# Row maxima of two heads in the two row halves of TensorE, and one head pair's near bias moved to GpSimd

**Profiler page.** How to read it: one execution, slowest core, us unless ns; L and a number is a source line. 1 busy time by engine, 2 the same in 40 slices (tenths; PEclk the granted TensorE clock), 3 DMA queues, 4 the chain that set the end, 5 groups by cost and what they waited for, 6 DMA issues and landing times. The chain is left out here.

```text
span 1248.3 us, 23817 instructions
## 1 busy us (share of the span) xinstructions
PE 1127.3 (90%) x5707; PEld 661.2 (53%) x5708; DVE 798.8 (64%) x2062; ACT 595.3 (48%) x1471; POOL 656.2 (53%) x681
## 2 busy tenths in 40 slices
PE   4689579999999999999997999699999999999876
PEld 1345313344444343434443465488888888888632
DVE  4366388878889898989852444255555555555766
ACT  0245315667676767666766232244444444444300
POOL 0001013535388888888888676255555555555500
PEclk9989858999999999999999999899999999999989
DMA  6967998866577777676321873385555555555798
GB/s 151 160 236 261 268 125 128 95 87 101 87 138 161 148 146 158 134 169 134 125 103 70 340 298 119 107 317 170 169 172 163 168 165 165 174 166 168 270 360 347
DMA packets 121507, 219.21 MB, mean 176 GB/s; under 512 B 19721, under 2 KB 95200, under 8 KB 118260
## 3 DMA queue, kind: packets, MB, share of 16 engines
q1 hardware_dynamic: 97244, 157.49, 52.4%
q0 software_dynamic: 19968, 56.67, 12.6%
q10 hardware_dynamic: 4224, 4.19, 1.0%
HBM read 126.90 MB, written 95.56 MB: 178 GB/s over the span
## 5 line engine op out<-in xcount | busy, mean ns | idle before, releaser
L699 DVE TENSOR_REDUCE at_nm<-at_s 128x1 f32<-128x512 f32 x512 | 325.4, 681 | 74.7 <-PE at_s L1141 70.8
L950 ACT ACTIVATE at_pr<-at_st 128x512 f32<-128x512 f32 x512 | 283.5, 598 | 138.8 <-PE at_st L1155 115.7
L1479 POOL DMA_INDIRECT y<-ex_y,ex_wi x224 | 220.3, 983 | 182.3 <-issue 111.4
L1060 POOL TENSOR_TENSOR at_pr<-at_pr,weights 128x436 f32<-128x436 f32 (+1 forms) x192 | 214.3, 1121 | 111.7 <-ACT at_pr L950 109.4
L1572 PE MATMUL ex_up<-weights,ex_xT 128*128 x896 | 234.8, 385 | 5.2 <-issue 5.2
L1141 PE MATMUL at_s<-weights 96*128 96x512 bf16 x512 | 204.8, 405 | 30.9 <-PEq L243 14.7
L1080 POOL DMA_INDIRECT slots<-rt_rows,rt_slots x192 | 189.5, 987 | 57.6 <-issue 44.9
L1155 PE MATMUL at_st<-weights 111*128 111x512 bf16 x512 | 193.1, 385 | 1.1 <-ACT at_pr L950 0.7
L1572 PEld LDWEIGHTS ex_up<-weights,ex_xT 128*128 128x128 f32 x896 | 167.3, 191 | 40.9 <-issue 19.5
L1500 ACT ACTIVATE ex_sg<-ex_up 128x128 f32<-128x128 f32 x224 | 62.1, 277 | 209.3 <-PE ex_up L1572 209.3
L1175 PE MATMUL at_o<-at_pr,at_vt 128*32 128x512 f32 x1024 | 137.2, 608 | 10.0 <-POOL at_pr L1060 10.0
(11 more groups left out here) (175 smaller groups left out, 1252.4 us busy)
## 6 DMA issues: line engine op xcount, KB each, us to landing
ex_x<-slots SPq DMA_DIRECT2D x224, 160.0 KB, 2.3
weights<-parts SPq DMA_DIRECT2D x192, 128.0 KB
weights<-y SPq DMA_DIRECT2D x16, 1536.0 KB, 13.2
parts<-pr_parts SPq DMA_DIRECT2D x8, 1536.0 KB, 5.6
weights<-in_experts SPq DMA_DIRECT2D x8, 1536.0 KB, 22.0
slots<-rt_padrow SPq DMA_DIRECT2D x33, 160.0 KB, 2.7
pr_x<-in_x SPq DMA_DIRECT2D x8, 512.0 KB, 8.1
pr_cT<-in_ctxT SPq DMA_DIRECT2D x8, 512.0 KB, 8.2
```

The source lines that it names most:

```text
L699: v.reduce_max(nm[:, j:j + 1], sp_[j % 3][:, :], X, negate=True).then_inc(c["mx"].sem, 1)
L950: s.activation(pr[k % 4][:, j, :], st_[m % 3][:, :], ACT.Exp).then_inc(c["ex"].sem, 1)
L1060: g_.tensor_tensor(pr[k % 4][:, :, lo:hi], pr[k % 4][:, :, lo:hi], near[:, h_:h_ + 2, at:at + hi - lo], ALU.mult).then_inc(c["mul"].sem, 1)
L1479: g.indirect_dma_start(sc["y"], bass.IndirectOffsetOnAxis(ap=wi[u][:, 1:2].bitcast(U32), axis=0), y[u % YR][:, :], None, bounds_check=NY - ...
```

**Old kernel.**

| | before |
|---|---|
| time, median of 3 | 1248.26 us (1248.09 to 1249.98) |
| profiled execution: its time, its span | 1250.36 us, 1248.3 us |
| TensorE (PE) busy | 1127.3 us, 90% |
| VectorE (DVE) busy | 798.8 us, 64% |
| GpSimd (POOL) busy | 656.2 us, 53% |
| ScalarE (ACT) busy | 595.3 us, 48% |
| mean granted clock | 0.96 |

**Reference program.**

```python
B, S, E, H, D = 8, 512, 256, 16, 16
q, k, v = ...                                # per batch and head 512 x 16
scores = einsum('bhsd,bhkd->bhsk', q, k) + bias      # bias: 32 relative-position buckets per head
attn = softmax(scores)                       # float32
x = x + einsum('bhsk,bhkd->bshd', attn, v).reshape(B, S, E) @ Wo
x = x + experts(layernorm(x))                # 32 experts, top 6, and a shared one
```

**Change tried.** Score tiles are taken in pairs: the same 128 queries of an even and of the next odd head. From batch 1 on they use the first four terms alone, 64 rows. The even head's come from the first 64 rows of the stacks as before; the odd head's are loaded into rows 64 to 127 of three extra buffers (`odd`), so that the two matmuls, issued one after the other, use different halves of the array's rows. The pair waits once for its banks. Batch 0 keeps the six terms on 96 rows, in the new order. The two score matmuls of a chunk now both stand between its two transposed ones. Of the eight head pairs, pair 7 moves from `PE_PAIRS` to `POOL_PAIRS`. One table of the expert stage (`seen`) shares memory with a residual buffer and is loaded after two more waits.

```diff
-PE_PAIRS = (1, 7)
+PE_PAIRS = (1,)
...
+        odd=[count(f"at_odd{i}", 16 * 2 * HALF // D) for i in range(RING)],
...
 def score_tiles(k, first):
-    if not first:
+    if not first or k >= CH // 2:
         return [(1, 2 * k), (1, 2 * k + 1)]
     if k < CATCH_UP:
         return [(0, NS - 4 * (CATCH_UP - k) + i) for i in range(4)]
-    if k < CH // 2:
-        return [(1, j) for j in range(*(NH2 * (k + i - CATCH_UP) // (CH // 2 - CATCH_UP) for i in range(2)))]
-    return [(1, 2 * k), (1, 2 * k + 1)]
+    return [(1, j) for j in range(*(2 * (NH2 // 2 * (k + i - CATCH_UP) // (CH // 2 - CATCH_UP)) for i in range(2)))]
+
+def score_tile(j):
+    return 2 * (j // (2 * TB)) + j % 2, j % (2 * TB) // 2
+
+RING = 3
+HALF = P // 2
...
+        odd = [sb(f"odd{i}", [P, 2, S], BF16) for i in range(RING - 1)]
+        odd.append(spare[:, 2 * TB * E:2 * TB * E + S].bitcast(BF16).rearrange("p (k s) -> p k s", k=2))
...
+            def load_odd(n, i):
+                at = (n - 1) * (H // 2) + i
+                slot, used = at % RING, at - RING
+                if used >= 0:
+                    sp.wait_ge(c["s"].sem, c["s"].value(used // (H // 2) + 1, 2 * TB * (used % (H // 2) + 1)))
+                for t_, terms in enumerate(TERMS[0:HALF // D]):
+                    for k in range(2):
+                        src = sc["parts"][n, k, (2 * i + 1) * D:(2 * i + 2) * D, terms[k], :]
+                        sp.dma_start(odd[slot][HALF + t_ * D:HALF + (t_ + 1) * D, k, :], src).then_inc(c["odd"][slot].sem, 16)
...
-                v.reduce_max(nm[:, j:j + 1], sp_[j % 3][:, :], X, negate=True).then_inc(c["mx"].sem, 1)
+                h_, qb = score_tile(j)
+                v.reduce_max(nm[:, h_ * TB + qb:h_ * TB + qb + 1], sp_[j % 3][:, :], X, negate=True).then_inc(c["mx"].sem, 1)
...
             def scores(n, j):
-                h_, qb = j // TB, j % TB
-                if j == 0 or j >= 3:
-                    t.wait_ge(c["mx"].sem, c["mx"].value(n, max(j - 2, 0)))
+                h_, qb = score_tile(j)
+                if j % 2 == 0:
+                    t.wait_ge(c["mx"].sem, c["mx"].value(n, max(j - 1, 0)))
...
-                t.matmul(sp_[j % 3][:, :], qs[0:KQ, n % 2, h_, qb * P:(qb + 1) * P], ks[0:KQ, n % 2, h_, :], start=True, stop=True).then_inc(c["s"].sem, 1)
+                at = slice(qb * P, (qb + 1) * P)
+                if n == 0:
+                    q, k = qs[0:KQ, 0, h_, at], ks[0:KQ, 0, h_, :]
+                elif h_ % 2 == 0:
+                    q, k = qs[0:HALF, n % 2, h_, at], ks[0:HALF, n % 2, h_, :]
+                else:
+                    i = (n - 1) * (H // 2) + h_ // 2
+                    q, k = odd[i % RING][HALF:P, 0, at], odd[i % RING][HALF:P, 1, :]
+                if n and j % (2 * TB) == 0:
+                    i = (n - 1) * (H // 2) + h_ // 2
+                    t.wait_ge(c["odd"][i % RING].sem, c["odd"][i % RING].value(i // RING))
+                t.matmul(sp_[j % 3][:, :], q, k, start=True, stop=True).then_inc(c["s"].sem, 1)
...
                     def one():
-                        if todo:
-                            ahead, j = todo.pop(0)
+                        for ahead, j in todo[0:2]:
                             scores(n + ahead, j)
+                        del todo[0:2]
```

More of the change, by code:

```diff
@@ L598, in attend @@
         num, start, tab_i = rt("num", [P, 2]), rt("start", [P, 2]), rt("tab_i", [P, 4, 2], I32)
-        seen, lane = rt("seen", [P, 2 * P], I32), rt("lane", [P, 1])
+        seen, lane = x1[0][:, 0, 0:2 * P].bitcast(I32), rt("lane", [P, 1])
         sp_ = [ps(f"s{i}", [P, S]) for i in range(3)]
@@ L644, in _ @@
             load_stacks(sp, sc, qs, ks, c["stack"], 1, 1, 0)
+            for i in range(RING):
+                load_odd(1, i)
             sp.dma_start(wo[:, :, :], a["wo"].rearrange("(c p) e -> p c e", p=P)).then_inc(c["once"], 16)
@@ L650, in _ @@
             for n in range(B):
+                if 1 <= n < B - 1:
+                    load_odd(n + 1, 2)
                 if n + 1 < B:
@@ L655, in _ @@
                 if n + 1 < B:
+                    load_odd(n + 1, 3)
                     sp.wait_ge(c["st"].sem, c["st"].value(n - 1))
@@ L659, in _ @@
                 residual(n)
+                if n + 1 < B:
+                    load_odd(n + 1, 4)
+                    load_odd(n + 1, 5)
                 if n >= 1:
@@ L671, in _ @@
                 if n + 1 < B:
+                    load_odd(n + 1, 6)
                     maxima(n + 1, 0)
+                    load_odd(n + 1, 7)
+                if n + 2 < B:
+                    load_odd(n + 2, 0)
+                    load_odd(n + 2, 1)
             sp.wait_ge(c["st"].sem, c["st"].value(B - 1))
@@ L686, in _ @@
             sp.dma_start(tiles[:, :, :], sc["tiletab"][0:3].rearrange("w p c -> (w p c)").rearrange("(o w i) -> o w i", o=1, w=3)).then_inc(r["tiles"], 16)
+            sp.wait_ge(c["x1_out"].sem, c["x1_out"].value(B - 2))
+            sp.wait_ge(r["xn"].sem, r["xn"].value(B - 2))
             sp.dma_start(seen[:, :], sc["tiletab"][3].rearrange("p c -> (p c)").rearrange("(o i) -> o i", o=1).to_broadcast([P, 2 * P])).then_inc(r["tiles"], 16)
```

**Forecast.** The prediction took TensorE to bound the attention, with GpSimd taking over once scatters run and VectorE the next floor before. Terms of -13, -2 and +3 summed to -12 us: 1236 us, range 1222 to 1250.

**Effect.** Run time went up by 4.8%.

The changed kernel takes 1308.29 us (median of 4, 1306.03 to 1312.4) against 1248.86 us: a ratio of 1.0479, with a 95% interval of 1.0451 to 1.0507. It is 59 us slower. Its profiled execution took 1312.4 us and spans 1310.5 us.

The account below looks back on a forecast made before the run.

Parts of the forecast that it names:

- the sum: Attention stage, whole forecast: -13 early, -2 in five batches with scatters, +3 in the last batch, -12 us.
- Side by side takes back 6.7 us a batch.: Attention scores on TensorE: 32 pairs running side by side in two row halves save 32 x 0.21 us, in seven batches.
- The analogy to the value matmuls: TensorE: a pair's matmuls touch different rows, like the value matmuls' four column groups, so overlap was expected to be real.
- GpSimd's added multiplications: Attention on GpSimd: four more multiplications a batch at 1.12 us, 4.5 us.
- gain 2 us: Five batches from the third on, GpSimd the limit under scatters: 0 to 1 us gained each, 2 us in all.
- lose only 3 in the last one: Last attention batch: computes no scores ahead, gets only the added multiplications, loses 3 us.
- 13 us gained early: Before scatters run, VectorE's 53 us the floor: 5 us each from the first two batches, 3 from the third.
- 5 and 10 us were forecast: First two attention batches, without scatters: 5 us gained in each.
- The forecast's sum of 61.1 us: GpSimd per batch with scatters, busy time plus scatter issue gaps: 56.6 of 62 us before, 61.1 after.
- The rival that the forecast named: Late attention batches: probability ring cannot average over scatters, 4.5 us added in six batches, +27 against 13, 1262 us; slower 0.12.
- the scatters in two thirds of a batch: Late attention batches, in the rival: scatters on GpSimd fill two thirds of each batch.

**Why the prediction was wrong.**

The forecast was 1236 us, 12 us faster; the kernel got 59 us slower. Three steps failed.

**The main cause was not in the sum at all: 448 new DMA loads.** The odd heads' rows are loaded into a ring of three small buffers, and the forecast added up only what TensorE, VectorE and GpSimd compute. With all but the first three pairs' loads left out the changed kernel takes 1271.96 us instead of 1308.29, so they cost 36 us of the 59. The loads are small, 7 MB in all, but SyncE issues them in one order with the stacks of queries and keys (1.5 MB each time, the operands of the other matmuls): in one case the matmuls that needed eight loads of 16 KB started only 11 us after the last of these was issued, with the DMA engines occupied up to its last 2 to 3 us (shares of 1.16 and 1.14). TensorE stood 45 us for the odd rows in the attention, thirteen times; before it stood 1.4 us for any load. Behind seven of the thirteen waits its first matmul already ran at the clock's lower level, about 0.6 us for 512 columns instead of 0.39, and the mean granted clock in the attention fell from 1.00 to 0.94. With the loads made but TensorE reading a buffer that is never reloaded the kernel takes 1279.24 us: 29 us are the wait with its consequences, 7 us stay with the loads themselves. The before trace gave the hint. SyncE waited 65.8 us there for its own small writes of maxima, and such a write of 24 KB took up to 10.1 us; one that was the next transfer behind a load of the stacks had SyncE wait from 234.0 to 243.4 us (SyncE's waits before: total, times, longest):

```profile
SPq L624 <- DMA negmax<-at_nmT: 65.8, 15, 10.1
```

Five of TensorE's waits, 23 us, are for odd rows loaded at this same place, and they end within 0.1 us of such a write's landing. Whether an earlier place in the order, a deeper ring or larger packets (each load of 16 KB makes 32 packets: 135829 against 121507 for 448 loads) would have saved the 36 us was not tried. The Trainium skill, "DMA: Bandwidth & Descriptors", section "Issuing engines are not separate DMA queues", says that DMAs of all engines interleave on the same 16 DMA engines. No run here issued the loads from another engine; what the trace shows is that the 16 engines were occupied during the wait.

**"Side by side takes back 6.7 us a batch."** That the two matmuls overlap was right: both start at the same time in the trace. What failed is the price of each: the forecast took the gap of 0.21 us between two full-height matmuls and did not ask what lies between two kinds. From a full-height matmul to the half pair, and from the pair to the next full-height one, are 0.32 us each, 0.64 together; three gaps of 0.21 to 0.23 us, with the same work one after the other, make 0.66. With all score tiles on 96 rows instead of halves the kernel is 1.6 us slower (1273.54 against 1271.96), and with pair 7 on TensorE 2.0 us (1253.83 against 1251.82): 2 us gained, not 47 (7 x 6.7). The Trainium skill, "TensorEngine Tiling (Array Packing)", section "Key Properties", says that a change of tiling mode drains TensorE; the trace fits that, with 0.10 us more at each of two changes. The analogy to the value matmuls was half right: eight of those come in one group, so the step into their form (0.31 us) is paid once for eight, here two such steps are paid for two matmuls.

**GpSimd's added multiplications: the right mechanism, sized too low.** The forecast had GpSimd taking over as the limit in the batches with scatters, but let these still gain 2 us and lose only 3 in the last one, after 13 us gained early. With pair 7 alone moved to GpSimd the kernel takes 1262.87 us, 13.3 us more than before. GpSimd's power instruction, once a batch, comes 3.7 us earlier the first time and 5.9 us the second (343.60 us, before 349.46), where 5 and 10 us were forecast. Every period after that is 64.7 to 65.6 us. Before, the same periods were 63.5 to 63.6 us four times, then 61.1 and 59.1 us: 5.7 us are lost in the four, 9.6 us in the last two. In one period of 64.7 us GpSimd is busy 57.0 us, spends 4.4 us in gaps before its scatters and waits 2.6 us for others, so its own work needs 62 us. The forecast's sum of 61.1 us was near that. But it was held against 62 us in every batch, as if a batch could get as short as the busiest engine's sum, and the last two periods before the change, 61.1 and 59.1 us, were as long as this sum or shorter. The last value matmul starts 8.2 us later (701.2, before 693.0); the other 5 us fall behind the attention and were not followed. The rival that the forecast named, 27 us lost against 13 gained, had the right sign for this part; from the second power instruction to the last 15 us were lost. That it said 1262 us, as this run measured, is luck, since its 13 us of gain counted the halves. (It also put the scatters in two thirds of a batch; they stand in 24 of 32 chunks, three quarters.)

**How they add up.** 36 us for the loads; 20 us for pair 7 on GpSimd in the new order (1271.96 against 1251.82 with it back on TensorE); 1.5 us for the order and halves themselves (1.0016 of the kernel before). That makes 58 of 59 us. Pair 7 costs 7 us more in the new order than alone. Why was not isolated: GpSimd's waits for ScalarE up to 700 us rise from 74.4 us with pair 7 alone moved to 89.5 us with the new order too, and the second transposed tile of a chunk now stands behind both score tiles, so a later release of GpSimd's input is likely, but argued only. Part of it is there from the first batch on: with pair 7 moved, the order and halves make GpSimd's first power instruction 5.7 us later (290.27, else 284.55), the last 11.2 us (744.50, else 733.34).

**What to carry to other kernels.**

Count the transfers that a change adds and read from the trace how long the smallest transfer on that queue already takes to land; a 16 KB load behind 2 MB was a late load here, and a ring of three buffers with one order of issue lets a late engine make its own loads later. Look at the line that issues a load, and not only at the name of its memory: here one name stood for two kinds of loads. Price a change of matmul form by the gap between unlike neighbours and group many of a form together: one pair between two full-height matmuls gained next to nothing here. Hold an engine's sum against the period of each batch, and not against one typical batch: where another engine has less to do, the same sum becomes the limit.

**What the runs showed of the hardware.**

- Changing between full-height matmuls and matmuls on 64-row halves costs 0.10 us each way with the granted clock at 1.00 (0.32 us between starts instead of 0.21 to 0.23, 512 columns). About the same, 0.31 us, stands between a full-height matmul and the value matmuls on 32 columns (272.54 to 272.85 us of the kernel on 96 rows), in the kernel before too.
- Two 64-row matmuls into different PSUM banks start at the same time and both take 0.39 us.
- After six stands of TensorE of 4.2 to 6.7 us for a load, and after one of 2.85 us, the first matmul took 0.58 to 0.61 us, the lower level; after the five of 0.2 to 1.9 us it took 0.37 to 0.39 us. After one of 3.91 us the first still took 0.39 us, and one that started 1.1 us later 0.59. So the length of the stand alone does not decide it.
- A scatter of GpSimd's that follows a multiplication starts after a gap of 0.17 us, one directly behind another scatter after 0.30 us (with pair 7 alone moved, 538 to 604 us of the span).
